# Attention with four batches in a tile of lower and a tile of upper queries

### What does this kernel compute?

```python
# x, ctx: (64, 64, 128) = batches, positions, width; 16 heads of 64
x = x + xattn(layernorm(x), ctx)
q, k, v = (in @ W.T).reshape(batch, seq, 16, 64)     # q of layernorm(x), k and v of ctx
w = einsum('bqhd,bkhd->bhqk', q, k) / sqrt(64) + mask + causal   # causal: key <= query
out = einsum('bhqk,bkhd->bqhd', softmax(w), v) @ Wo.T + bo
# then 16 gated experts of width 64, the best 2 per row, and a shared one
x = x + moe(layernorm(x))
```

### What was edited?

A tile now holds half of the queries of four batches: one tile the 32 lower ones of each, one the 32 upper ones. By the causal mask the lower queries see only the first 32 keys, so that the scores of a lower tile, 16 heads of 32 keys, fill one bank; those of an upper tile fill two as before. A bank is made of four products of 32 columns. Masks, maxima, exponentials, sums and scaling run on three banks a group where they ran on four; the other half of the lower tile's probabilities is set to zero once. Both tiles are turned as before, and a product with the context takes one batch with both its tiles. A group has a lower slot (upper scores of this group, six blocks of keys, two batches by context) and an upper slot (lower scores of the next group, two blocks, the sum of all heads, two batches). Seven blocks of keys take other banks, two of them go into score banks. The rows are put into this order on the host. The buffers r_hi and r_lo hold one group, and the experts' x2 two quads.

```diff
-        key_bank = [bank[2], bank[3], bank[4], bank[2]]
-        pv_bank = [bank[0:2], bank[3:5]]
+        key_bank = [bank[2], bank[6], bank[2], bank[3], bank[4], bank[2], bank[6], bank[5]]
+        pv_bank = [bank[0:2], bank[3:5], bank[0:2], bank[3:5]]
         score_bank = bank[5:7]
...
+        def nth(group, r, half=0):
+            return 3 * group + (2 + half if r else 1)
+        def probs_part(r, half):
+            if r == 0:
+                return probs[:, 0, :, 0:HALF], slice(0, HEADS)
+            return probs[:, 1, 8 * half:8 * half + 8, :], slice(8 * half, 8 * half + 8)
...
-            def scores(pair, s, mask_too=False):
-                parity, r = s // 2, s % 2
-                for half in range(2):
-                    at_least(pe, masked, 2 * (pair - 1) + half + 1)
+            def scores(group, parity, r, mask_too=False):
+                for half in range(1 + r):
+                    if r == 0:
+                        at_least(pe, masked, 3 * group - 1)
+                    else:
+                        at_least(pe, masked, 3 * group + 1 - half)
                     if mask_too:
                         nc.tensor.matmul(score_bank[half][:], ident_b[:],
-                                         maskb[:, bass.ds(pair, 1), :].to_broadcast([P, 8, SEQ]),
+                                         mask_up[:, bass.ds(group, 1), :].to_broadcast([P, 8, SEQ]),
                                          start=True, stop=False)
-                    for b in range(2):
-                        col = r * P + b * SEQ
-                        last = nc.tensor.matmul(score_bank[half][b * SEQ:(b + 1) * SEQ, :],
-                                                xt[:, parity, col:col + SEQ],
-                                                keys[:, parity, 8 * half:8 * half + 8, col:col + SEQ],
+                    for b in range(4):
+                        queries, first_key = r * P + b * HALF, b * SEQ
+                        part = (keys[:, parity, :, first_key:first_key + HALF] if r == 0 else
+                                keys[:, parity, 8 * half:8 * half + 8, first_key:first_key + SEQ])
+                        last = nc.tensor.matmul(score_bank[half][b * HALF:(b + 1) * HALF, :],
+                                                xt[:, parity, queries:queries + HALF], part,
                                                 start=not mask_too, stop=True)
                     last.then_inc(scores_done, 1)
...
-            def probs_by_ctx(s, b):
-                parity, r = s // 2, s % 2
+            def probs_by_ctx(parity, b):
                 for part in range(3):
                     w = c_lo if part == 1 else c_hi
                     m = pt_lo if part == 2 else pt_hi
                     for h2 in range(2):
                         rows = slice(h2 * SEQ, (h2 + 1) * SEQ)
-                        last = nc.tensor.matmul(pv_bank[b][h2][:], w[rows, parity, 2 * r + b, :],
-                                                m[rows, :, b * SEQ:(b + 1) * SEQ],
+                        last = nc.tensor.matmul(pv_bank[b][h2][:], w[rows, parity, b, :],
+                                                m[rows, :, parity, :, b * HALF:(b + 1) * HALF],
                                                 start=(part == 0), stop=(part == 2))
...
+            def lower_slot(i, parity, first, last):
+                group = 2 * i + parity
+                start_up, last_group = first and parity == 0, last and parity == 1
+                if start_up:
+                    pe.wait_ge(mask_made, 2)
+                elif not last_group:
+                    pe.wait_ge(keys_copied, 8 * group + 10)
+                scores(group, parity, 1, last_group)
+                if start_up:
+                    pe.wait_ge(zero_made, 3)
+                    pe.wait_ge(mask_made, 3)
+                else:
+                    pe.wait_ge(r_lo_made, 8 * group - 7)
+                pe.wait_ge(probs_made, nth(group, 0))
+                turn_probs(0, 0)
+                if not start_up:
+                    pe.wait_ge(r_lo_made, 8 * group - 6)
+                turn_probs(0, 1)
+                if not first:
+                    turn_attn(group - 2, acc[:, GT:2 * GT])
+                if not last_group:
+                    if not start_up:
+                        project_keys(1 - parity, 2, key_bank[2])
+                        pe.wait_ge(r_lo_made, 8 * group - 5)
+                        project_keys(1 - parity, 3, key_bank[3])
+                    pe.wait_ge(b_lo_made, 3) if start_up else pe.wait_ge(r_lo_made, 8 * group - 4)
+                    project_keys(1 - parity, 4, key_bank[4])
+                    if not start_up:
+                        pe.wait_ge(keys_copied, 8 * group + 11)
+                    project_keys(1 - parity, 5, key_bank[5])
+                    pe.wait_ge(masked, nth(group, 1, 1))
+                    project_keys(1 - parity, 6, key_bank[6])
+                if last_group:
+                    logits(0, key_bank[0])
+                if not last_group:
+                    project_keys(1 - parity, 7, key_bank[7])
+                if not start_up:
+                    pe.wait_ge(pt_lo_made, 4 * group + 2)
+                    probs_by_ctx(1 - parity, 2)
+                    if not last_group:
+                        pe.wait_ge(keys_copied, 8 * group + 13)
+                    pe.wait_ge(r_lo_made, 8 * group - 4)
+                    probs_by_ctx(1 - parity, 3)
+            def upper_slot(i, parity, first, last):
+                group = 2 * i + parity
+                last_group = last and parity == 1
+                start_up = first and parity == 0
+                def sum_heads():
+                    pe.wait_ge(r_lo_made, 8 * group)
+                    at_least(pe, attn_copied, group - 1)
+                    at_least(pe, x2_made, group - 1)
+                    add_heads(range(HEADS))
+                if not last_group:
+                    pe.wait_ge(xt_landed[1 - parity], 16 * (i + parity + 1))
+                    pe.wait_ge(keys_copied, 8 * group + 16)
+                    scores(group + 1, 1 - parity, 0)
+                else:
+                    sum_heads()
+                    pe.wait_ge(masked, 3 * GROUPS)
+                    turn_x2(1, x2_bank, xn2)
+                if start_up:
+                    pe.wait_ge(pt_lo_made, 4 * group + 2)
+                else:
+                    pe.wait_ge(r_lo_made, 8 * group - 3)
+                pe.wait_ge(probs_made, nth(group, 1, 0))
+                turn_probs(1, 0)
+                if not start_up:
+                    pe.wait_ge(r_lo_made, 8 * group - 2)
+                if last_group:
+                    pe.wait_ge(probs_late, 1)
+                else:
+                    pe.wait_ge(probs_made, nth(group, 1, 1))
+                turn_probs(1, 1)
+                if not last:
+                    pe.wait_ge(ct_lo_made, group + 3)
+                    project_keys(parity, 0, key_bank[0])
+                    project_keys(parity, 1, key_bank[1])
+                if last and not last_group:
+                    turn_x2(0, key_bank[0], xn2_first)
+                if not start_up and not last_group:
+                    sum_heads()
+                pe.wait_ge(pt_lo_made, 4 * group + 4)
+                pe.wait_ge(ctx_lo_made, group + 1)
+                probs_by_ctx(parity, 0)
+                probs_by_ctx(parity, 1)
+                if last_group:
+                    turn_attn(group - 1, acc[:, GT:2 * GT])
+                    pe.wait_ge(r_lo_made, 8 * group + 2)
+                    probs_by_ctx(parity, 2)
+                    pe.wait_ge(r_lo_made, 8 * group + 4)
+                    probs_by_ctx(parity, 3)
...
+                heads = slice(4 * v, 4 * v + 4)
+                sub(pt_lo[:, heads, parity, r, :], turned[v][:].rearrange("p (h q) -> p h q", q=P),
+                    pt_hi[:, heads, parity, r, :]
+                    ).then_inc(pt_lo_made, 1)
+            def r_low(group, b):
                 for h2 in range(2):
-                    dve.wait_ge(r_hi_made, 4 * pair + 2 * b + h2 + 1)
-                    pick = lambda t: t[:, parity, :, col:col + SEQ].rearrange("p (n a) q -> p n a q", a=2)[:, :, h2, :]
-                    sub(pick(r_lo), pv_bank[b][h2][:].rearrange("p (n q) -> p n q", q=SEQ), pick(r_hi)
-                        ).then_inc(r_lo_made, 1)
...
+            def lower_slot(i, parity, first, last):
+                group = 2 * i + parity
+                last_group = last and parity == 1
+                for half in range(2):
+                    if last_group:
+                        maximum_in_bank(group, 1, half)
+                        shift_from_bank(group, 1, half)
+                    else:
+                        mask_scores(group, 1, half)
+                        maximum(group, 1, half)
+                probs_t_low(group, parity, 0, 0)
+                probs_t_low(group, parity, 0, 1)
+                sums(group, 1)
```

(170 more changed lines are left out.)

386 lines of the change are left out of this document (105 added, 281 removed).

### What did one profiled run look like?

How to read it: one execution, slowest core, us unless ns; L and a number is a source line. 1 busy time by engine, 2 the same in 40 slices (tenths; PEclk the granted TensorE clock), 3 DMA queues, 4 the chain that set the end, 5 groups by cost and what they waited for, 6 DMA issues and landing times.

```text
span 528.0 us, 11205 instructions
## 1 busy us (share of the span) xinstructions
PE 507.8 (96%) x3332; PEld 403.9 (76%) x3332; DVE 417.3 (79%) x987; ACT 337.3 (64%) x630; POOL 349.7 (66%) x349
## 2 busy tenths in 40 slices
PE   7989999999999999999999999989899999999995
PEld 4757778878877887887788777777688787788884
DVE  5699789789879888887888788965888776775764
ACT  3657667566666666675666667764667666766553
POOL 3646657576576656665764764816888778778884
PEclk9999999999999999999999999999999999999999
DMA  8041011010110110110100002004225144253251
GB/s 269 19 163 34 7 42 31 11 40 1 39 40 0 40 40 0 40 40 0 40 10 29 30 27 101 1 2 161 82 83 161 61 143 128 75 160 101 84 181 40
DMA packets 21005, 33.74 MB, mean 64 GB/s; under 512 B 3891, under 2 KB 8051, under 8 KB 20851
## 3 DMA queue, kind: packets, MB, share of 16 engines
q1 hardware_dynamic: 20080, 31.84, 19.5%
q10 hardware_dynamic: 898, 1.58, 0.9%
HBM read 31.04 MB, written 2.36 MB: 63 GB/s over the span
## 4 chain that ended last, share of the span: by engine, by line
PE 63%; POOL 12%; issue 9%; DVE 8%; ACT 5%; DMA 1%; ACTq 1%; POOLq 0%; DVEq 0%; SPq 0%
PE bank L486 12%; PE bank L488 12%; PE bank L487 12%; PE bank L531 11%; POOL keys L448 9%; PE bank L551 9%; PE bank L540 6%; DVE r_lo L991 3%; POOL r_lo L453 2%; DVE keys L1271 1%; ACT r_hi L797 1%; ACT probs L797 1%; DMA keys<-in_wq 1%; PE bank L575 1%; ACT probs L863 1%
## 5 line engine op out<-in xcount | busy, mean ns | idle before, releaser
L991 DVE TENSOR_TENSOR r_lo<-bank,r_hi 128x512 fp32r<-128x512 f32 (+1 forms) x135 | 84.4, 684 | 39.6 <-ACT r_hi L797 37.2
L385 POOL TENSOR_TENSOR probs<-probs,inv 128x512 f32<-128x512 f32 x63 | 64.9, 1050 | 73.1 <-DVE inv L1081 73.1
L448 POOL TENSOR_TENSOR keys<-keys 128x512 f32<-128x512 f32 x64 | 88.3, 1386 | 29.4 <-DVE keys L1271 27.2
L797 ACT ACTIVATE r_hi<-bank 128x512 fp32r<-128x512 f32 (+1 forms) x135 | 70.0, 603 | 52.3 <-PE bank L551 52.3
L377 POOL TENSOR_TENSOR probs<-probs,row_max 128x512 f32<-128x512 f32 x60 | 62.6, 1044 | 39.1 <-DVE row_max L1069 39.1
L486 PE MATMUL bank<-ct_hi,m_hi 128*128 128x256 f32 x256 | 76.0, 297 | 2.3 <-DVE m_lo L991 1.7
L797 ACT ACTIVATE keys<-bank 128x512 f32<-128x512 f32 x128 | 72.7, 590 | 8.3 <-PE bank L488 6.6
L486 PE MATMUL bank<-r_hi,b_hi 128*128 128x256 f32 x256 | 72.9, 285 | 0.1
L487 PE MATMUL bank<-r_hi,b_lo 128*128 128x256 f32 x256 | 72.4, 283 | 0.0
L488 PE MATMUL bank<-r_lo,b_hi 128*128 128x256 f32 x256 | 72.3, 283 | 0.0
L488 PE MATMUL bank<-ct_lo,m_hi 128*128 128x256 f32 x256 | 72.2, 282 | 0.0
(11 more groups left out here) (148 smaller groups left out, 1230.5 us busy)
## 6 DMA issues: line engine op xcount, KB each, us to landing
keys<-routes SPq DMA_DIRECT2D x128, 128.0 KB, 2.9
craw<-in_ctx SPq DMA_DIRECT2D x32, 128.0 KB, 2.8
ctr<-in_ctx_t SPq DMA_DIRECT2D x16, 128.0 KB, 2.2
xt<-in_x_t SPq DMA_DIRECT2D x16, 128.0 KB, 2.3
out_x<-craw SPq DMA_DIRECT2D x8, 256.0 KB, 2.9
xall<-in_x SPq DMA_DIRECT2D x1, 1536.0 KB, 7.2
keys<-in_w_gate SPq DMA_DIRECT2D x1, 576.0 KB, 3.5
keys<-in_wq SPq DMA_DIRECT2D x2, 256.0 KB, 4.0
```

The costliest lines, as they stand in the source:

```text
L385: nc.gpsimd.tensor_tensor(part, part, inv[:, 8 * half:8 * half + 8].unsqueeze(2).to_broadcast([P, 8, SEQ]), ALU.mult).then_inc(probs_made, 1)
L448: nc.gpsimd.tensor_tensor(at, at, ring[:, n, :], ALU.mult).then_inc(scaled, 1)
L797: copy = lambda dst, src: nc.scalar.activation(dst, src, ACT.Copy)
L991: sub = lambda dst, a, b: nc.vector.tensor_tensor(dst, a, b, ALU.subtract)
```

### How long did it take before?

| what | us |
|---|---|
| median of 3 runs | 529.59 (529.55 to 529.68) |
| profiled execution: its time | 529.75 |
| its span | 528.0 |
| busy of the span: TensorE, VectorE, ScalarE, GpSimd | 507.8, 417.3, 337.3, 349.7 |
| busy in 90 to 134 us (steady attention): the same four | 44.00, 37.47, 29.03, 27.97 |

### What happened to the run time?

Change in run time: +1.6%.

| | before | after |
|---|---|---|
| median, us | 529.57 (529.41 to 529.68, 4 runs) | 538.88 (536.83 to 540.28, 4 runs) |
| profiled execution: time, span | 529.75, 528.0 | 538.2, 536.5 |
| busy: TensorE, VectorE, ScalarE, GpSimd | 507.8, 417.3, 337.3, 349.7 | 500.0, 388.2, 331.3, 321.2 |
| a steady group (mean of nine or ten) | 20.65 | 20.63 |
| upper scores of the last group (15) begin | 332.04 | 329.20 |

The kernel became slower: ratio 1.0161, 95% interval 1.0131 to 1.0191. All engines are busy for less time, and the kernel takes 9 us more. The last four lines of the table place the loss: the steady stretch is level, and the end of attention, from the last upper scores to the first product of the experts, takes 357.54 - 329.20 = 28.34 us where it took 17.35.

What follows compares the result with a forecast made beforehand. TensorE was taken to bound steady attention. From 529.6 us, 15 us of scores came off and 3 us of waits were added, with start and experts even: 517.6 us, range 511 to 528 us.

Steps and rivals of the forecast that it cites:

- One score bank less a group saves 0.94 us: Steady attention on TensorE: one of four score banks a group goes, 0.94 us each, 15 us over 16 groups.
- The strongest way to a slower kernel: Score banks: only two quarter products run at once, 5.6 us against 3.75 us, about 559 us; any slower result 0.14.
- Only 0.2 us a group is given back: Steady groups: new waits in the upper slot return 0.2 us a group, 3 us in all.
- the low parts of r: Upper slot: VectorE's second r_lo pass ends at about 107.5, the transposes want its bank at about 107.6.
- the slack of the scaling: Upper tile: GpSimd's scaling ends 106.40, transposes begin 108.11; 1.4 us shorter slot and 0.94 us score bank about use it up.
- The end and the start are even: Start of the kernel: one mask pass swapped for one score bank less, even; no separate cost given for attention's end.
- The experts' part: The experts, after attention: claimed unchanged.

### Why was the prediction wrong?

The prediction was 517.6 us (511 to 528); the kernel took 538.88 us, up from 529.57, ratio 1.0161 (1.0131 to 1.0191).

**The cause.** The new tiling takes 0.88 us of scores out of every group of four batches, but the steady stretch gained nothing, since TensorE then waited in each group for ct_lo, the low part of the next context, made late by GpSimd; and the end of attention became 11 us longer. With only GpSimd's split of the context moved in front of its softmax passes (except in the first two groups) the kernel took 528.58 us, 10.3 less, and a group 19.84 us for 20.63. With the end changed as well, the last tile turned before the sum over heads and TensorE kept at work in its waits, it took 524.45 us, ratio 0.9915 (0.9896 to 0.9935) to the kernel before. The forecast was missed by 21.3 us, and these two places make up nearly all of it. At the upper scores of the last group the changed kernel was only 332.04 - 329.20 = 2.8 us ahead, 9.2 short of the 12 that were forecast; from there to the experts it lost 11.0 us. The rest, 1.1 us, is 0.35 us in the experts and the distance of the profiled executions from the medians. That the first place is the wait for ct_lo is shown by the run that took it away: the kernel was then 11.8 us ahead at the same point, and its end, 27.3 us long, took away all but 1.8 of them.

**One score bank less a group saves 0.94 us: right, it saved 0.88.** Four 32-column products side by side took 0.99 us for a bank and 1.85 us for two, where two 64-column products a bank had taken 1.87 us for two; the sum per group fell from 3.74 to 2.85 us. The Trainium skill, TensorEngine Tiling (Array Packing), section Tiling Modes, lists 128x32 as four tiles that work independently; the 0.99 us for a bank of four agrees, next to 0.94 us for a bank of two. The strongest way to a slower kernel, that only two of the four run at once (559 us), did not happen. The kernel was slower for another reason, which the prediction did not name.

**Only 0.2 us a group is given back: this step failed first.** The prediction looked at two things that the upper slot waits for: the low parts of r (the products with the context) and the scaled probabilities. It called the slack of the scaling about used up. By its own figures it was overdrawn: 108.11 - 106.40 = 1.7 us of slack against a shift of 1.4 + 0.94 = 2.3 us. The scaling came in time all the same: GpSimd came forward by 0.4 us too, and of the two passes of the scaling the last, which ended at 112.79, is wanted only by the second half of the transposes (112.55 to 113.64). The low parts brought no wait either. The prediction stopped there. Behind the scaling GpSimd has two more passes, 1.3 us, and the first key block of the upper slot needs the second. In the kernel before, this result was ready 1.08 us before use (118.24 and 119.32). The change brings the key block forward against the start of the lower slot by 1.41 us, as that slot fell from 10.43 to 9.02 us, and by 0.88 us for the score bank, 2.3 us in all; GpSimd's chain came forward by only 0.45 us (ct_lo was ready 12.00 us after the start of the lower slot, now 11.55). So it is late by 2.3 - 1.08 - 0.45 = 0.8 us, and that is what TensorE waited. 0.2 us stood where 0.8 us was to be written: the same subtraction, done for one more thing that the slot waits for, would have shown it. With the split moved a group took 19.84 us, and the forecast had 20.65 - 0.94 + 0.2 = 19.91. GpSimd was busy for only 25 us of 44 at that time; what counted was the order of its work.

**The end and the start are even: wrong by 11 us at the end.** The forecast dealt with steady groups, and a start and an end that keep their cost. From the last group's upper scores to the first product of the experts it was 17.35 us, and 28.34 after. Its parts: (a) Two of a group's four batches are now multiplied with the context one slot later, so one set of 12 products, 1.6 us, is left over for the end; part of the lead at the last group (329.20 against 332.04) was only such put-off work. (b) The last slot opens with the sum over all heads of the group before, which needs low parts that VectorE begins only at 338.11 us: 3.1 us of waiting, and behind the sum 1.6 us for the low parts of the last tile. All waits of the end add up to 7.8 us (1.66, 3.11, 1.57, 1.00, 0.22 and 0.26) where there were 1.9, so 5.9 us more. (c) Behind the first of these waits, from 336.1 us on, the granted clock was at half, and the sum over heads took 8.4 us; with filler in the waits, products that nobody reads, and nothing else changed, it took 5.85 us and the kernel 535.66 us, 3.2 less. Together 1.6 + 5.9 + 3 = 10.5 of the 11 us. Of the three only the clock was taken away by itself; (a) and (b) are read from the rows. The order of the last slot has some share in (b). With the last tile turned before the sum the kernel took 535.89 us, but there the fall of the clock moved rather than went away. At a clock of 1.00 throughout, the end took 25.83 us with filler in the old order and 24.34 us with filler, the new order and the split moved: 1.5 us for order and split together. The Trainium skill, TensorE: Matmul & The Clock Gate, Part 1, says that a gate on TensorE's clock follows how busy it has been; the filler run agrees, with a granted clock of 1.00 where it had been 0.50.

**What stays open.** With all moves the end still took 24.34 us, 7.0 more than before. Put-off products (1.6 us) and the filler that covers waits (5.3 us) come to that size, but no run took the waits themselves away, so this stays an argument. At the upper scores of group 14 the changed kernel was 3.8 us ahead, and 3.9 already at those of group 1. Of this 3.0 us were products put off (12 with the context, two blocks of keys); where the other 0.8 us came from was not tried.

**The experts' part: right,** 178.61 and 178.96 us.

### What carries over to other kernels?

When an engine at its limit gets less to do, everything that fed it just in time must come earlier: list each thing that it waits for in the slot, with the time it is ready and the time it is used, down to the last pass behind the one that looks critical, and subtract the shift from every slack. Small passes with early inputs belong into the idle time in front of a dependent chain, not behind it, but check the first rounds, where their loads may not have landed. And price the last iteration by itself: work that a new order puts off is paid there, without other work to cover its waits, and with TensorE's clock at stake.

### What was not expected of the hardware?

TensorE's granted clock went to its lower level after a wait of only 1.66 us and 0.8 us of work behind it (from 336.1 us on; 0.61 in 335 to 340 us, 0.50 in the next five), in a stretch where the kernel before, with waits of 0.67 and 1.21 us, kept 1.00. Three kernels with such a fall spread widely: 536.83 to 540.28 us for the changed kernel, 526.71 to 531.76 us with the split moved in all but the first two groups, 529.36 to 532.62 us with split and order changed, but 524.22 to 525.88 us with filler in the waits. A fall need not bring spread, though: with only the last tile turned before the sum four runs took 535.7 to 536.02 us. The same wait of 1.66 us did not always bring the fall: with the last tile turned before the sum it came only behind the sum, and with the split moved as well, in front of it and once more behind it.
